# Two graph stages of a SAGE and attention kernel taken by pairs of tiles, with a shared list of edges multiplied once over 256 columns

**Profiler page.** One profiled execution on the slowest core, in us unless ns is written; L12 is line 12 of the kernel. 1 busy time (PEld: TensorE's weight loads), 2 busy tenths in 40 slices (PEclk: granted clock), 3 DMA queues, 4 the chain that ended last, 5 costly groups with the idle time before them and its releaser, 6 DMA issues. The chain is left out here.

```text
span 2580.4 us, 51088 instructions
## 1 busy us (share of the span) xinstructions
PE 1876.1 (73%) x12376; PEld 1647.7 (64%) x12376; DVE 1979.2 (77%) x8223; ACT 1394.5 (54%) x3711; POOL 1747.8 (68%) x1706
## 2 busy tenths in 40 slices
PE   0000888888886778777776999999999566666665
PEld 0000777777776667666665888888888455555565
DVE  7988655656564555556555999999999599998999
ACT  4695444434342222222222666666667688888887
POOL 2003777777775777777775777777772677777775
PEclk9999999999998999999998999999999699998989
DMA  6685877878785788888886988888887577777776
GB/s 210 213 300 184 232 234 231 232 227 235 223 241 177 222 236 232 234 233 232 229 228 189 256 263 262 262 263 262 261 264 218 140 194 192 193 191 185 192 188 169
DMA packets 597894, 576.03 MB, mean 223 GB/s; under 512 B 80647, under 2 KB 558509, under 8 KB 597568
## 3 DMA queue, kind: packets, MB, share of 16 engines
q1 hardware_dynamic: 402272, 337.58, 43.9%
q0 software_dynamic: 54208, 105.85, 18.9%
q10 hardware_dynamic: 141120, 129.32, 14.6%
HBM read 372.40 MB, written 207.75 MB: 225 GB/s over the span
## 5 line engine op out<-in xcount | busy, mean ns | idle before, releaser
L635 POOL DMA_INDIRECT rows<-tab,idx x1251 | 1306.7, 1045 | 514.2 <-issue 376.1
L853 PE MATMUL bank<-mask,rows 128*128 128x128 f32 (+1 forms) x3528 | 650.3, 322 | 249.3 <-DMA rows<-tab,idx 226.5
L853 PEld LDWEIGHTS bank<-mask,rows 128*128 128x128 f32 x3528 | 549.4, 196 | 326.2 <-issue 214.1
L1269 DVE TENSOR_TENSOR sage<-bank,sage 128x256 f32<-128x256 f32 x588 | 248.5, 423 | 471.2 <-PE bank L853 468.1
L635 POOL DMA_INDIRECT rows<-tab_c,idx x417 | 420.4, 1008 | 184.9 <-issue 115.9
L723 ACT ACTIVATE sage<-bank,b_col 128x256 f32<-128x256 f32 x392 | 186.0, 474 | 658.0 <-PE bank L879 655.6
L1249 DVE TENSOR_SCALAR mask<-iota,dcol 128x256 f32<-128x256 f32 (+1 forms) x1251 | 405.0, 355 | 0.1
L954 PE MATMUL bank<-ident,mask 128*128 128x128 f32 x784 | 143.3, 311 | 196.7 <-ACT mask L783 195.7
L1280 DVE SCALAR_TENSOR_TENSOR sage<-sage 128x256 f32<-128x256 f32 x588 | 245.1, 417 | 4.6 <-ACT sage L723 4.6
L1275 DVE TENSOR_TENSOR sage<-sage 128x256 f32<-128x256 f32 x588 | 244.8, 416 | 1.9 <-DMA sage<-inv_d 1.6
L878 PE MATMUL bank<-sage,wcat 128*128 128x256 f32 x784 | 241.6, 391 | 0.0
(11 more groups left out here) (220 smaller groups left out, 3298.9 us busy)
## 6 DMA issues: line engine op xcount, KB each, us to landing
sage<-inv_d SPq DMA_DIRECT2D x588, 128.0 KB
turned<-sage ACTq DMA_DIRECT2D x392, 128.0 KB
tab<-sage ACTq DMA_DIRECT2D x392, 128.0 KB
sage<-turned SPq DMA_DIRECT2D x392, 128.0 KB
tab_c<-sage ACTq DMA_DIRECT2D x196, 132.0 KB
own_w<-tab_c SPq DMA_DIRECT2D x196, 132.0 KB, 2.7
tab<-sage SPq DMA_DIRECT2D x49, 512.0 KB, 3.8
xin<-tab SPq DMA_DIRECT2D x196, 128.0 KB
```

The costliest lines, as they stand in the source:

```text
L635: eng.indirect_dma_start(out=rows[:, s.win[w], 0:width], out_offset=None, in_=table, in_offset=bass.IndirectOffsetOnAxis(ap=idx[:, s.w + w ...
L853: m = eng.matmul(to[:, a:b], rows[:, s.win[w], 0:D], mask[:, s.mw[w], c:c + b - a], start=(w == 1), stop=(w == 2))
L1269: eng.tensor_tensor(agg_t[:, o.r, :], ps[:, 0:TILE], own_t[:, o.v, :], ALU.add).then_inc(S["sum_v"], 1)
```

**Starting point.**

| what | value |
|---|---|
| time, median of 3 runs | 2585.62 us (2583.4 to 2588.24) |
| profiled execution: its time, its span | 2582.03 us, 2580.4 us |
| TensorE busy | 1876.1 us (73%) |
| VectorE busy | 1979.2 us (77%) |
| ScalarE busy | 1394.5 us (54%) |
| GpSimd busy | 1747.8 us (68%) |
| mean HBM traffic | 223 GB/s |

**Reference program.**

```python
# x (50000, 128); 100000 edges src -> dst, sorted by dst; 3 layers, D = 128
h = relu(layernorm(x))
deg = segment_sum(ones, dst);  inv_deg = 1 / max(deg, 1)
for Wl, b, Wr in layers:                     # three SAGE layers
    agg = segment_sum(h[src], dst) * inv_deg
    h = leaky_relu(agg @ Wl.T + b + h @ Wr.T, 0.01)
x = x + h
h = relu(layernorm(x)) @ W                   # graph attention
e = leaky_relu(h@att_src [src] + h@att_dst [dst], 0.2), self loops too
x = x + segment_softmax(e, dst)-weighted segment_sum(h[src]) + bias
```

**Patch.** Stages one and two now go by pairs of tiles on every engine but GpSimd: one PSUM bank of 512 columns and one operation for each step of the pair (sum with own, mean, weights, bias, leaky relu, copy, loads and stores). In all three stages the list between the two tiles of a pair is multiplied once, over 256 columns that span both; a list between two pairs is still multiplied twice over 128. Stage three keeps one tile a step, with its sums, its addition of the self row and its mean for a pair in every second step. Rings grow: OWN from 7 to 8 tiles, the sums from 4 to 6, the copies from 4 to 6.

```diff
             def sums(s, ph):
 
-                eng.wait_ge(S["mask_done"], (ph - 1) * NG + s.t + 1)
-                wait(eng, S["sum_v"], kept(ph, s.t, len(ps_agg[ph])))
+                n = s.at(1)
+                q, nb = s.t // 2, len(ps_agg[ph])
+                to = ps_agg[ph][q % nb]
+                eng.wait_ge(S["mask_done"], (ph - 1) * NG + s.t + 2)
+                wait(eng, S["sum_v"], (ph - 1) * NG + 2 * max(q - nb + 1, 0))
                 rows_there(eng, s, ph)
-                to = ps_agg[ph][s.t % len(ps_agg[ph])]
-                for w, a, b in ((1, 0, TILE), (0, 0, P), (2, P, TILE)):
-                    c = a if w == 1 else P - a
-                    m = eng.matmul(to[:, a:b], rows[:, s.win[w], 0:D], mask[:, s.mw[w], c:c + b - a],
-                                   start=(w == 1), stop=(w == 2))
-                m.then_inc(S["agg_done"], 1)
+                eng.matmul(to[:, 0:TILE], rows[:, s.win[1], 0:D], mask[:, s.mw[1], :], start=True, stop=False)
+                eng.matmul(to[:, 0:P], rows[:, s.win[0], 0:D], mask[:, s.mw[0], P:TILE], start=False, stop=False)
+                rows_there(eng, n, ph)
+                eng.matmul(to[:, TILE:2 * TILE], rows[:, n.win[1], 0:D], mask[:, n.mw[1], :], start=False, stop=False)
+                eng.matmul(to[:, P:P + TILE], rows[:, n.win[0], 0:D], mask[:, n.mw[0], :], start=False, stop=False)
+                eng.matmul(to[:, P + TILE:2 * TILE], rows[:, n.win[2], 0:D], mask[:, n.mw[2], 0:P], start=False, stop=True
+                           ).then_inc(S["agg_done"], 2)
...
+                    o = s.at(-4)
                     if o.there:
...
+                        own_there(eng, o.at(1), ph)
+                        eng.wait_ge(S["t_v"], ka + o.t + 2)
+                        wait(eng, S["z_a"], ka + max(o.t + 2 - 2 * len(ps_zz[ph]), 0))
+                        to = ps_zz[ph][o.t // 2 % len(ps_zz[ph])][:, :]
+                        eng.matmul(to, wcat[:, ph - 1, D:2 * D], flat(own_t[:, o.v:o.v + 2, :]), start=True, stop=False)
+                        eng.matmul(to, wcat[:, ph - 1, 0:D], flat(agg_t[:, o.a:o.a + 2, :]), start=False, stop=True
+                                   ).then_inc(S["dense_done"], 2)
+                    o = s.at(-10)
                     if o.there:
...
+                        for i in range(2):
+                            turned_pair = new_t[:, o.v + i, :].rearrange("p (n j) -> p j n", j=2)
+                            for j in range(2):
+                                at = (2 * i + j) * P
+                                m = eng.transpose(ps_n[o.t // 2 % 2][:, at:at + P], turned_pair[:, j, :], ident[:, :])
+                        m.then_inc(S["tr_done"], 2)
+                pair_steps(5, two)
...
             def phase_3(s):
-                if s.there:
-                    sums(s, LAYERS)
+                for q in ahead(s, 1):
+                    if q.there and q.t % 2 == 0:
+                        sums(q, LAYERS)
...
+            def with_own(o, ph, n):
 
                 ka = (ph - 1) * NG
+                eng.wait_ge(S["agg_done"], ka + o.t + n)
+                own_there(eng, o.at(n - 1), ph)
+                wait(eng, S["dense_done"], kept(ph, o.t + n - 1, AGG))
+                ps = ps_agg[ph][o.t // n % len(ps_agg[ph])]
+                eng.tensor_tensor(flat(agg_t[:, o.a:o.a + n, :]), ps[:, 0:n * TILE], flat(own_t[:, o.v:o.v + n, :]), ALU.add
+                                  ).then_inc(S["sum_v"], n)
+
+            def mean(o, ph, n):
+
+                eng.wait_ge(S["sum_v"], (ph - 1) * NG + o.t + n)
+                inv_there(eng, o, ph)
+                to = flat(agg_t[:, o.a:o.a + n, :])
+                eng.tensor_tensor(to, to, flat(inv_b[:, o.r:o.r + n, :]), ALU.mult).then_inc(S["t_v"], n)
...
             def phase_3(s):
...
-                if o.there:
-                    with_own(o, LAYERS)
+                if o.there and o.t % 2 == 0:
+                    with_own(o, LAYERS, 2)
...
                 mask_part(s.at(3), LAYERS, 1)
-                if o.there:
-                    mean(o, LAYERS)
+                if o.there and o.t % 2 == 0:
+                    mean(o, LAYERS, 2)
```

More of the change, by code:

```diff
@@ L47 @@
 NRING = 6
-OWN = 7
+OWN = 8
+AGG = 6
+TURN = 6
+PAIRS = NG // 2
 NT = -(-N // P)
@@ L75, in __init__ @@
         self.v = off % OWN
+        self.a = off % AGG
+        self.h = off % TURN
         self.g = off // SG % GRING
@@ L102, in steps, with pair_steps, pairs_in, ahead_pairs @@
         body(Step(None, t))
+def pair_steps(late, body):
+    for p in range(PAIRS + late):
+        body(Step(None, 2 * p))
+def pairs_in(slot, ring):
+    return len(range(slot // 2, PAIRS, ring // 2))
+def ahead_pairs(s, d):
+    return [s.at(2 * k) for k in range(d + 1)] if s.t == 0 else [s.at(2 * d)]
 def ahead(s, d):
@@ L383, in build @@
         general += [f"gn_{n}{k}" for k in range(LAYERS + 2) for n in ("ld", "st")]
-        main = [f"{n}{k}" for n, ring in (("ol", OWN), ("sq", OWN), ("il", RING), ("cl", RING)) for k in range(ring)]
+        main = [f"{n}{k}" for n, ring in (("ol", OWN // 2), ("sq", OWN // 2), ("il", RING // 2), ("cl", DEEP)) for k in range(ring)]
         S.update((n, S[of]) for n, of in zip(general, main, strict=True))
@@ L396, in own_there, with inv_there, turned_out, rows_out @@
             else:
-                eng.wait_ge(S[f"ol{g.v}"], 16 * ((ph - 2) * (NG // OWN) + g.uses(OWN) + 1))
+                eng.wait_ge(S[f"ol{g.v // 2}"], 16 * ((ph - 2) * pairs_in(g.v, OWN) + g.uses(OWN) + 1))
+        def inv_there(eng, g, ph):
+            eng.wait_ge(S[f"il{g.r // 2}"], 16 * ((ph - 1) * pairs_in(g.r, RING) + g.uses(RING) + 1))
+        def turned_out(eng, ph):
+            for v in range(0, OWN, 2):
+                wait(eng, S[f"sq{v // 2}"], 16 * min(ph - 1, LAYERS - 1) * pairs_in(v, OWN))
+        def rows_out(eng, ph):
+            for h in range(0, TURN, 2):
+                wait(eng, S[f"nh{h // 2}"], 16 * min(ph - 1, LAYERS - 1) * pairs_in(h, TURN))
         block = ctx.enter_context(nc.Block())
@@ L403, in pair_rows, with two_tiles, two_turned, flat @@
             return a[t * TILE:(t + 1) * TILE, :].rearrange("(p j) d -> p j d", j=2)
+        def two_tiles(a, t):
+            return a[t * TILE:(t + 2) * TILE, :].rearrange("(i p j) d -> p i (j d)", i=2, j=2)
+        def two_turned(a, t):
+            return a[t * P:(t + 2) * P, :].rearrange("(i p) e -> p i e", i=2)
+        def flat(a):
+            return a.rearrange("p i e -> p (i e)")
+        def joined(a):
+            return a.rearrange("p i j d -> p i (j d)")
         def kept(ph, t, ring):
@@ L482, in fast_sync, with two @@
             for ph in range(1, LAYERS + 1):
-                for v in range(OWN):
-                    wait(eng, S[f"sq{v}"], 16 * (ph - 1) * (NG // OWN))
+                turned_out(eng, ph)
                 def load(g):
                     if ph > 1:
[L489 to L497, removed]
+                        wait(eng, S["dense_done"], kept(ph, g.t + 1, OWN))
+                        eng.dma_start(own_t[:, g.v:g.v + 2, :], two_turned(turned[(ph - 1) % 2], g.t)
+                                      ).then_inc(S[f"ol{g.v // 2}"], 16)
+                    wait(eng, S["t_v"], kept(ph, g.t + 1, RING))
+                    eng.dma_start(flat(inv_b[:, g.r:g.r + 2, :]),
+                                  inv_d[g.t:g.t + 2, :].rearrange("t e -> (t e)").partition_broadcast(P)
+                                  ).then_inc(S[f"il{g.r // 2}"], 16)
+                def two(s):
+                    for g in ahead_pairs(s, 2):
                         if ph == 1 and g.there:
-                            wait(eng, S["ot_done"], g.t - RING + 1)
-                            eng.dma_start(xin[:, g.r, :, :], pair_rows(tab[0], g.t)).then_inc(S[f"x_ld{g.r}"], 16)
+                            wait(eng, S["ot_done"], g.t + 2 - RING)
+                            eng.dma_start(joined(xin[:, g.r:g.r + 2, :, :]), two_tiles(tab[0], g.t)
+                                          ).then_inc(S[f"xp{g.r // 2}"], 16)
                     if ph == 1 and s.t == 0:
@@ L505, in phase, with phase_3 @@
                         eng.wait_ge(S["inv_st"], 16)
-                    for g in ahead(s, 2):
+                    for g in ahead_pairs(s, 1):
                         if g.there:
                             load(g)
+                def phase_3(s):
+                    for g in ahead(s, 2):
+                        if g.there and g.t % 2 == 0:
+                            load(g)
                     g = s.at(-2)
-                    if ph == LAYERS and g.there:
+                    if g.there:
                         wait(eng, S["x1_v"], g.t - RING + 1)
@@ L513, in phase @@
                     o = s.at(-6)
-                    if ph == LAYERS and o.there:
+                    if o.there:
                         eng.wait_ge(S["x1b_v"], o.t + 1)
```

(128 more changed lines are left out.)

49 lines of the change are left out of this document (16 added, 33 removed).

**After the run.** The kernel now needs 1.7% more time.

| | before | after |
|---|---|---|
| median | 2584.31 us (8 runs, 2582.02 to 2588.24) | 2627.11 us (8 runs, 2623.6 to 2636.03) |
| ratio, 95% interval | 1 | 1.0169 [1.0153, 1.0185] |
| span of the profiled execution | 2580.4 us | 2622.4 us |

A forecast was written before the change was run, and what follows sets the result against it. The prediction took GpSimd's gathers to bound stages one and two and TensorE stage three; 0 from both stages, +2 us at their ends and -14 us in stage three gave -12 us, 2573 us, range 2558 to 2587.

The forecast's parts named there:

- That the gathers set the pace of stages one and two: Stages one and two: 277 GpSimd gathers at 1.34 us each fill the 370 us stretch of stage two; other engines partly idle.
- That leaving the gathers as they are leaves their time as it is, so 0 from both stages: Stages one and two: the 417 gathers of each stay as they are, savings on other engines lie off the path, 0 us.
- One us more at each of the two ends of stages: Ends of stages one and two: last pairs drain through a longer skew in larger pieces, about +1 us each.
- 14 us less in stage three: Stage three, TensorE: two passes of 256 columns for four of 128 save at most 28 us, perhaps nothing; half taken, 14 us.
- VectorE's saving: Stage three: two operations of 512 for four of 256 save 328 ns a pair, 32 us, so TensorE stays the limit.
- The way to the other side that was named: Stage three: bursts on TensorE and VectorE cause 0.25 us wait a pair, 25 us, about 2597 us; slower by over 0.2%: 0.12.

**Why the prediction was wrong.**

The prediction was 2573 us, faster with a chance of 0.68; the kernel takes 2627.1 us, 42.8 us more than before.

**That the gathers set the pace of stages one and two: right.** The gaps between them sum to 126.8 us in each of the two stages in both kernels, and each stage is as long as its 417 gathers with these gaps and the last store. It is why less work on TensorE, VectorE and ScalarE brought nothing there.

**That leaving the gathers as they are leaves their time as it is, so 0 from both stages: this step failed, and it is the main cause.** The 1251 gathers of three stages went from 1045 to 1088 ns. In stages one and two that is 17.0 and 20.0 us, 37.0 of the 42.0 us between the two traces. A gather that starts while VectorE runs the mean (the product with 1/degree) or the leaky relu is held, and is let go about 0.13 us before the end of that operation or of the next. The change made the mean and the leaky relu 681 ns long instead of 417 ns, one right behind the other. As many gathers as before met them (186 for 189), and each lost 0.33 us instead of 0.11 us: 62.0 us of excess for 21.2 us. The control is in the same trace: under the equally long addition with one input from PSUM (688 ns) 90 gathers started and lost 0.1 us together.

Three runs changed VectorE's operations alone. With the mean and the leaky relu replaced by a multiplication with a constant, which reads one tensor and is shorter (0.42 to 0.45 us for 0.68 us at 512 columns), the paired kernel fell to 2594.4 us, the kernel before only to 2572.8 us, so half of the distance went with those two operations. The shorter stand-ins held gathers in the same way. With VectorE's order of one tile at a time put back and all else paired, the kernel took 2610.1 us. With each operation cut into two halves back to back, it took 2617.6 us; gathers were held through both halves of the leaky relu, and stage three lost 6.0 us by the split.

The Trainium skill, SBUF — State Buffer, section Who interferes with whom, says that a VectorE instruction with two SBUF inputs contends with a GpSimd instruction that reads SBUF, and that one with at most one SBUF input outside the two-port modes does not. The trace agrees on both: 62.0 us of excess under the mean and the leaky relu, 0.1 us under the addition from PSUM. The same section says that `tensor_scalar` can enter a two-port mode and then contend; the masks and the stand-ins for the mean and leaky relu, which are `tensor_scalar` and held gathers to about 0.13 us before their end, go with that.

The profile before had this on it: a mean gather of 1028 ns where most took 1.00 us, and single gathers of 1.18 and 1.25 us just where a 256-wide mean ran. The prediction took the 1.03 us as a constant of GpSimd.

**One us more at each of the two ends of stages: right in sign, too small.** The gap from the last gather of a stage to the first of the next rose from 15.1 and 15.5 us to 18.1 and 17.6 us, 5.1 us together.

**14 us less in stage three: wrong in size.** From its first gather to the attention's first the stage went from 623.8 to 621.8 us. With the shared list multiplied twice again it took 624.6 us, and the whole kernel 2625.6 us, the same as after within its interval. So the merged multiplication saved about 3 us there, as if TensorE's time for the sums went nearly by the columns, which stay the same. VectorE's saving was oversized as well: 328 ns a pair was computed from means, but neighbouring operations overlap in the trace, a 256-wide one taking 0.34 us from start to start and a 512-wide one 0.60 us, which leaves 0.16 us a pair; VectorE went from 97.4% to 96.5% busy. The gathers' longer time was hidden here, since TensorE and VectorE ended the stage: the wait behind the last gather shrank from 54.3 to 38.0 us.

**The way to the other side that was named** (waits between TensorE and VectorE in stage three, 2597 us) wasn't the one: stage three didn't grow.

**What stays open.** By the estimate for evenly spread starts, the length of the two operations explains a mean hold of 0.23 us of the 0.33 us, and 22 gathers held through mean and leaky relu make 0.07 us more. But the starts aren't spread evenly: in the kernel before, 68 of the 137 gathers that met the mean started 0.03 to 0.04 us into it and 53 started 0.29 us into it, where a hold is over. That the estimate gives the 0.11 us of the kernel before is therefore partly chance. What sets these offsets wasn't found. Two runs that shifted VectorE's operations against the gathers came out otherwise than expected: with the old order put back 46 gathers fell just ahead of the mean and lost 0.57 us each, and with two leaky relus put together in the kernel before, 20 to 30 us were expected and 4.7 us measured. The changes also moved holds to the masks: 3.2 us in the paired kernel, 19.4 us with the multiplications by a constant, 31.1 us with the old order. Nor is it shown that two tensors from SBUF hold a gather more than one does, as no run compared them at the same length.

**What to carry to other kernels.**

Where GpSimd's gathers set the pace, compare their mean with their median, and look at what VectorE ran when the long ones started: here nearly all of the difference was taken under its operations in SBUF, and a change on VectorE alone raised it. Widening VectorE's operations whose inputs all lie in SBUF saves VectorE time and makes each hold longer (here 0.11 to 0.33 us); the addition with one input from PSUM held nothing, and splitting an operation into halves back to back helped little. Where an engine is slack, merging its instructions gained nothing, so ask only what the merged ones get in the way of.

**What the runs showed of the hardware.**

- A gather that starts under a VectorE operation with two SBUF inputs is let go 0.12 to 0.14 us before that operation (or the next) ends, in both widths, if its usual 0.997 us are counted back from its end.
- A `tensor_scalar` with one SBUF input does the same: a gather that started 0.03 us into one of 0.41 us was held 0.25 us, to 0.13 us before its end.
- An addition of 512 columns with one input from PSUM and one from SBUF (688 ns) held none of the 90 gathers that started under it.
- The hold can span two operations: a gather that started 0.20 us ahead of a mean was held until the leaky relu behind it ended (1.82 us in all), while one that started 0.04 us into a mean was let go at that mean's end though the leaky relu followed at once (1.25 us). What decides between the two was not isolated.
- Two 256-wide leaky relus back to back held gathers up to 0.57 us, through both; two 256-wide means back to back held those that started in their first 0.1 us only 0.25 us, through the first. Eight gathers that started 0.17 to 0.26 us into the second mean were held 0.7 to 0.8 us, through both leaky relus behind it.
